# Counting of pairs: turnings, logarithm and clipping of one pair placed among the chunks of the next

## The chip, the cores and the metric

The kernel runs on one core of a Trainium2 chip. The metric is the device time of one execution in microseconds: before the change 9920.33 us, the median of three runs (9914.92 to 9921.78). Engines are called as in the profile: PE (TensorE, PEld its weight loads), DVE (VectorE), ACT (ScalarE), POOL (GpSimd), SP (SyncE, which here only issues DMAs).

## The reference

Four graph layers, one after the other, on one graph of 3125 nodes and 103125 edges (each drawn edge in both directions, and loops). The second layer, three rounds of graph attention, and the third, two graph convolutions, both use only *how often* a source sends to a target:

```python
def _gat_layer(h, src, dst, Ws, Wd, a_s, a_d, bias):
    e = jax.nn.leaky_relu(alpha_s[src] + alpha_d[dst], NEG_SLOPE)
    ...
    alpha = ex / (denom[dst] + EPS)
    out = jax.ops.segment_sum(xs[src] * alpha[:, :, None], dst, num_segments=N)

def gcn_conv(feat, src, dst, W, b):
    ...
    agg = jax.ops.segment_sum(h[src], dst, num_segments=n)
```

So the kernel makes, once, the dense matrix of counts (targets by sources, 3200 x 3200 floats) for the convolutions and the logarithm of it for the attention, where it is added to the scores.

## The kernel before, in words

`group_edges` first sorts the edges by target. Then `count_pairs` (L1062 to L1360), the stage that the change touches, makes both matrices and writes them to DRAM (`c.counts`, `c.logs`), from which the later layers read. The 25 blocks of 128 targets are taken two at a time, as 13 pairs; the last has one block. The loop over groups of 64 edges (`Fori(0, many)`) runs once in every pair of these data.

For one pair:

- SP loads the ids of the sources (`pair_ids`, 2 x 64 KB, L1139). There is one buffer, and the load waits for `ids_free`.
- DVE splits each id in a block (0 to 24) and a place in it (0 to 127) (L1307 to L1316), PE transposes this (L1184, "the split"), DVE copies it (L1321) and compares it with counting rows: `pair_hi_hot` (L1323) and, for a chunk of 16 targets of each block, `pair_lo_hot` (L1327, "a hot"). There are 8 chunks, with two buffers for the hots.
- PE multiplies the two for each target, 32 small products a chunk (L1194), in one of two buffers of PSUM. ACT copies them to `pair_counts` (L1225) and says `kept`.
- Now sources lie on the partitions and targets in the columns. PE turns each of 2 x 25 tiles of 128 x 128 (`turn_counts`, L1175) in 14 "quads" of four tiles (the last of a block has one), with two buffers; ACT copies each quad out (L1236, "an out") and says `moved`. When all 14 are out, ACT issues the DMA of 3.28 MB to `c.counts` (L1240).
- ACT takes the logarithm of `pair_counts` (L1244) and says `logged`; DVE clips it in place (`tell`, L1349) and says `told`; ACT issues the DMA of 3.28 MB to `c.logs` (L1249), on the same queue as that of the counts.

`pair_counts`, `pair_logs` and `pair_turned_sb` have two buffers each, for even and odd pairs. The order on each engine is written out by hand. PE does the chunks of pair p + 1 and then turns pair p. ACT copies the chunks of pair p + 1, copies out the quads of pair p, issues its counts, takes its logarithm and issues the logarithms of pair p - 1. DVE makes the hots of pair p + 1 and clips the logarithm of pair p - 1. On SP nothing but ids is issued here, each as soon as DVE has read the ids before. Meanwhile, up to about 1605 us, POOL gathers rows of x (L1153) for the next stage.

Of the kernel before, what the change touches and what calls it, by code (L numbers as in the profile page):

```python
# [1061 lines left out]
def count_pairs(nc, top, z, c, a):  # L1062
# [8 lines left out]
    with ExitStack() as ctx:  # L1071
# [40 lines left out]
        def each_pair(eng, visit):  # L1112
            visit(0, 0)
            with eng.Fori(0, PAIRS // 2) as two:
                for k in range(2):
                    visit(two * 2 + (k + 1), (k + 1) % 2)
# [6 lines left out]
        with nc.Block() as block:  # L1123

            @block.sync
            def _(sp):
                sp.wait_ge(plan_ready, 1)

                def pair(p, _):
# [13 lines left out]
                each_pair(sp, pair)  # L1143
# [20 lines left out]
            def _(pe):  # L1164
                pe.wait_ge(plan_ready, 1)

                def turn_counts(p, k, parts):
                    many, first = steps(pe, p)
                    pe.wait_ge(kept, (first + many) * CHUNKS_OF + 2)
                    for b in range(parts):  # L1170
                        for t in range(TURNS):
                            q = b * TURNS + t
                            pe.wait_ge(moved, p * (2 * TURNS) + (q + 1))
                            for r in range(4 * t, min(4 * t + 4, NB)):
                                mm = pe.transpose(turned_ps[q % 2][:, r - 4 * t, :], counts[k][:, r, b, :], c.ident[:, :])  # L1175
                            mm.then_inc(turned, 1)

                def pair(p):
                    many, first = steps(pe, p)
                    with pe.Fori(0, many) as g:  # L1180
# [6 lines left out]
                        for u in range(CHUNKS_OF):  # L1187
                            pe.wait_ge(hot_ready, n * CHUNKS_OF + (u + 1))

                            pe.wait_ge(kept, n * CHUNKS_OF + (u + 1))  # L1190
                            for j in range(CHUNK):
                                for b in range(2):
                                    half = slice(b * GROUP, (b + 1) * GROUP)
                                    mm = pe.matmul(chunk_ps[u % 2][:, b, j * NB:(j + 1) * NB], lo_hot[half, u % 2, :, j],  # L1194
                                                   hi_hot[half, :, u * CHUNK + j], start=True, stop=True)
                            mm.then_inc(counted, 1)

                pair(0)
                with pe.Fori(0, PAIRS // 2 - 1) as two:
                    for k in range(2):  # L1200
                        pair(two * 2 + (k + 1))
                        turn_counts(two * 2 + k, k, 2)
                pair(PAIRS - 2)
                turn_counts(PAIRS - 3, 0, 2)
                pair(PAIRS - 1)
                turn_counts(PAIRS - 2, 1, 2)
                turn_counts(PAIRS - 1, 0, 1)

            @block.scalar
            def _(act):  # L1210
# [5 lines left out]
                def pair(p, k, unused=False):  # L1216
                    many, first = steps(act, p)
                    if not unused:
                        act.wait_ge(logged, p + (-1))
                    with act.Fori(0, many) as g:  # L1220
                        n = act.snap(first + g)
                        with act.If(g < 1):
                            for u in range(CHUNKS_OF):
# [3 lines left out]
                                               .rearrange("p b (j h) -> p b h j", h=NB)).then_inc(kept, 1)  # L1227

                def finish(p, k, earlier, parts=2):
                    act.wait_ge(counts_out[k], earlier * 16 + 16)  # L1230
                    for b in range(parts):
                        for t in range(TURNS):
                            q = b * TURNS + t
                            rows = min(4, NB - 4 * t)
                            act.wait_ge(turned, p * (2 * TURNS) + (q + 1))
                            nc.scalar.copy(turned_sb[k][:, b, 4 * t * P:(4 * t + rows) * P],  # L1236
                                           turned_ps[q % 2][:, 0:rows, :]
                                           .rearrange("p r d -> p (r d)")).then_inc(moved, 1)
                    act.wait_ge(moved, p * (2 * TURNS) + (parts * TURNS + 2))
                    act.dma_start(c.counts[bass.ds(p * (2 * P), parts * P), :].rearrange("(b p) i -> p b i", p=P),  # L1240
                                  turned_sb[k][:, 0:parts, :]).then_inc(counts_out[k], 16)

                    act.wait_ge(logs_out[k], earlier * 16 + 16)
                    nc.scalar.activation(logs[k][:, :, 0:parts, :], counts[k][:, :, 0:parts, :], ACT.Ln,  # L1244
                                         bias=few[:, 0:1]).then_inc(logged, 1)

                def tell(p, k, parts=2):
                    act.wait_ge(told, p + 1)
                    act.dma_start(c.logs.rearrange("(h p) j -> p h j", p=P)[:, :, bass.ds(p * (2 * P), parts * P)],  # L1249
                                  logs[k][:, :, 0:parts, :]).then_inc(logs_out[k], 16)  # L1250

                pair(0, 0, unused=True)
                pair(1, 1, unused=True)
                finish(0, 0, 0)
# [16 lines left out]
            def _(v):  # L1271
# [1432 lines left out]
```

## Time and profile before

| | before |
|---|---|
| median of three runs | 9920.33 us |
| the profiled execution | 9917.62 us |
| its span | 9915.7 us |
| busy: PE, DVE, ACT, POOL | 68%, 76%, 57%, 66% |
| mean granted clock of PE | 0.798 of full speed |
| pair counting, first `pair_left` to the last logarithms landed | 1500.91 to 1893.6 us |

The span is what the profiler recorded of one execution; the execution's own time is 1.9 us more. Shares of busy time are means over stages that differ, so a change of one stage is read in the stretch of time where this stage runs, here some 393 us of the span.

### The profile page before, as it was taken

Reading aid. Unit: us, or ns where it says so; the run is one execution under the profiler, and the core shown is the slowest. Engines: PE = TensorE matmul, PEld = TensorE weight load, DVE = VectorE, ACT = ScalarE, POOL = GpSimd, SP = SyncE. Lnnn points to the kernel's source line nnn. Section 1 sums busy time; section 2 is a strip of 40 time slices with the busy share of each in tenths; the row PEclk is TensorE's granted clock in tenths of the full one; section 3 lists DMA queues with packets and bytes.
Section 4 is the critical chain, followed back from the end, with each engine's and each line's share of the span. In section 5 each row is a group of like instructions: output and inputs, shape, how many; then the busy total and the mean of one; then the engine's idle time right before and its main releaser. Section 6 shows DMA issues by size and latency. Waiting matters only on the chain. (4 is left out here: it accounts for less than half of the span.)

```text
span 9915.7 us, 222692 instructions
## 1 busy us (share of the span) xinstructions
PE 6712.3 (68%) x64938; PEld 5428.8 (55%) x64939; DVE 7556.3 (76%) x21630; ACT 5670.4 (57%) x12253; POOL 6538.7 (66%) x5762
## 2 busy tenths in 40 slices
PE   3893896466665666656666668878878867566775
PEld 2892895355554454544545445555555543266665
DVE  9779776577776677776777789989989980278886
ACT  4224226466665566655666659978979960044443
POOL 0777762177776777767777758858858851277776
PEclk8555556678787788877888889999999988788887
DMA  0210115532322323233232322212212226332323
GB/s 20 59 47 12 59 46 191 179 51 52 53 52 45 51 53 52 53 45 51 52 52 53 49 51 60 61 42 54 61 41 61 54 80 228 124 53 54 54 54 50
DMA packets 423323, 633.77 MB, mean 64 GB/s; under 512 B 275624, under 2 KB 332418, under 8 KB 399514
## 3 DMA queue, kind: packets, MB, share of 16 engines
q0 software_dynamic: 192912, 386.73, 19.5%
q1 hardware_dynamic: 162912, 160.51, 5.3%
q10 hardware_dynamic: 67401, 85.32, 2.5%
q8 instruction: 50, 0.82, 0.0%
q14 instruction: 48, 0.39, 0.0%
HBM read 529.07 MB, written 104.66 MB: 64 GB/s over the span
## 5 line engine op out<-in xcount | busy, mean ns | idle before, releaser
L898 POOL DMA_INDIRECT l_land<-table,l_words x3744 | 3595.8, 960 | 1173.7 <-issue 1163.2
L1796 POOL DMA_INDIRECT ell<-gat_stage_pay,gat_stage_at x816 | 1647.5, 2019 | 262.3 <-issue 248.3
L1475 PE MATMUL left_product_ps<-k_w,messageT 128*128 128x128 f32 x5616 | 1042.3, 342 | 528.9 <-ACT messageT L1510 528.9
L1475 PEld LDWEIGHTS left_product_ps<-k_w,messageT 128*128 128x128 f32 x5616 | 878.5, 238 | 735.9 <-ACT messageT L1510 735.9
L1891 ACT COPY gat_probT<-gat_ps 128x512 f32<-128x512 f32 (+1 forms) x2100 | 1017.8, 553 | 99.6 <-PE gat_ps L1836 76.6
L1469 PE MATMUL left_turned_ps<-ident,message 128*128 128x128 f32 x2808 | 564.4, 336 | 735.9 <-DVE message L1601 735.9
L244 POOL DMA_INDIRECT ell<-pay,position x816 | 841.3, 1031 | 292.6 <-issue 283.2
L2347 PE MATMUL rel_ps<-relation_parts,hot 128*128 128x128 bf16 x11328 | 777.5, 239 | 345.1 <-DVE hot L2448 344.0
L2347 PEld LDWEIGHTS rel_ps<-relation_parts,hot 128*128 128x128 bf16 x11328 | 755.2, 109 | 367.7 <-DVE hot L2448 366.5
L1526 ACT ACTIVATE weighed<-kept,l_prob 128x128 f32 x2784 | 889.2, 391 | 59.1 <-ACT l_prob L964 59.1
L1469 PEld LDWEIGHTS left_turned_ps<-ident,message 128*128 128x128 f32 x2808 | 389.2, 174 | 840.3 <-DVE message L1601 838.1
L295 PE MATMUL looked_ps<-count,loT_wide 128*128 (+1 forms) x3264 | 755.7, 384 | 47.4 <-issue 44.2
L1461 PE MATMUL rel_ps<-relation_parts,hotT 128*128 128x256 bf16 x4248 | 776.9, 335 | 2.0 <-ACT hotT L1505 2.0
L1522 ACT ACTIVATE right<-left_product_ps 128x512 f32<-128x512 f32 x702 | 418.2, 596 | 629.5 <-DVE l_score L1662 365.6
L295 PEld LDWEIGHTS looked_ps<-count,loT_wide 128*128 128x128 f32 x3264 | 744.6, 333 | 56.4 <-issue 53.6
L1836 PE MATMUL gat_ps<-ident,gat_logit 128*128 128x128 f32 x3750 | 581.5, 287 | 246.6 <-ACT gat_logit L1883 233.0
L1842 PE MATMUL gat_ps<-gat_probT,h 128*32 128x128 f32 x15000 | 711.8, 282 | 13.8 <-ACT gat_probT L1891 9.7
L1836 PE MATMUL gat_ps<-ident,work 128*128 128x128 f32 x3750 | 578.7, 285 | 183.8 <-ACT work L1883 158.4
L984 DVE TENSOR_REDUCE part<-weighed 128x128 f32<-128x1024 f32 x348 | 666.7, 1916 | 25.6
L353 ACT CAST loT_wide<-loT 128x512 f32<-128x512 bf16 x408 | 251.8, 618 | 700.2 <-PE looked_ps L299 669.5
L1836 PEld LDWEIGHTS gat_ps<-ident,gat_logit 128*128 128x128 f32 x3750 | 410.4, 142 | 412.8 <-ACT gat_logit L1883 264.4
L1592 DVE TENSOR_TENSOR hot<-iota_row,l_words 128x512 bf16<-128x512 f32 x354 | 245.3, 693 | 509.6 <-SPq L867 427.2
(350 smaller groups left out, 15830.2 us busy)
## 6 DMA issues: line engine op xcount, KB each, us to landing
gcn_edges<-counts SPq DMA_DIRECT2D x50, 1600.0 KB, 7.7
l_land<-table,l_words POOLq DMA_INDIRECT x3744
rows<-low_dram SPq DMA_DIRECT2D x34, 1536.0 KB
counts<-pair_turned_sb ACTq DMA_DIRECT2D x12, 3200.0 KB
logs<-pair_logs ACTq DMA_DIRECT2D x12, 3200.0 KB, 18.2
ell<-pay,position POOLq DMA_INDIRECT x816
ell<-gat_stage_pay,gat_stage_at POOLq DMA_INDIRECT x816
l_words<-ell SPq DMA_DIRECT2D x476, 8.0 KB
```

Of the source, the lines that this page charges most:

```text
L244: pool.indirect_dma_start(c.ells[0][:, :], bass.IndirectOffsetOnAxis(ap=position[:, 0, t:t + 1], axis=0), pay[:, t, :], None).then_inc(pla ...
L295: pe.matmul(looked_ps[r % HALVES][:, j, :], loT_wide[:, r % CAST, j, :], count[:, bass.ds(tile + j, 1), :].rearrange("p a n -> p (a n)"), ...
L898: pool.indirect_dma_start(self.land[:, p, s, :], None, table[:, :], bass.IndirectOffsetOnAxis(ap=self.words[:, p, s, 0:1], axis=0)).then_i ...
L1461: mm = pe.matmul(rel_ps[:, pair, :].rearrange("p s d -> p (s d)"), hotT[:, k * (H // 2) + j, :], parts[:, t, :, :].rearrange("p s d -> p ( ...
L1469: mm = pe.transpose(messageT_ps[:, k * H + j, :], message[:, k * H + j, :], c.ident[:, :])
L1475: mm = pe.matmul(right_ps[:, k * H + j, :], messageT[:, k, j, :], k_w[:, :], start=True, stop=True)
L1526: last = nc.scalar.activation(weighed[:, s, :], kept[:, bass.ds(n % 2, 1), s, :].rearrange("p a d -> p (a d)"), ACT.Copy, scale=soft.prob[ ...
L1796: pool.indirect_dma_start(c.ells[1][:, :], bass.IndirectOffsetOnAxis(ap=stage_at[n % 2][:, t:t + 1], axis=0), stage_pay[n % 2][:, t, :], N ...
L1836: mm = pe.transpose(ps[:, q % 4, r * P:(r + 1) * P], logit[t % 2][:, j * P:(j + 1) * P], c.ident[:, :])
L1842: mm = pe.matmul(ps[C * r:C * (r + 1), 4 + t % 2, 0:P], xs[:, 4 * q + r, t * C:(t + 1) * C], probT[:, q % 4 * 4 + r, :], start=(q == 0), s ...
L1891: nc.scalar.copy(probT[:, q % 4 * 4:q % 4 * 4 + rows_of(q), :].rearrange("p r d -> p (r d)"), ps[:, q % 4, 0:rows_of(q) * P]).then_inc(mov ...
L2347: mm = pe.matmul(rel_ps[:, k * H + s, :], hot[:, k, g, s, :], parts[:, g, t, :], start=(g == 0 and t == 0), stop=(g == PARTS - 1 and t == 2))
```

## The change

PE, ACT, DVE and SP get another order; no arithmetic changes.

- PE turns pair p - 1 among the chunks of pair p: after chunks 1, 3, 5 and 7 stand 3, 4, 3 and 4 quads, each group under a branch (`pe.If(g < 1)`).
- ACT copies these quads out behind the copies of the same chunks, and takes the logarithm of pair p - 1 in four pieces (6, 6, 6 and 7 of 25 blocks) behind the copies of chunks 2, 4, 6 and 7. After the pair it issues the counts of p - 1.
- DVE clips the logarithm of pair p - 2 in two pieces, ahead of its third and its sixth hot of pair p, and says `told` after the last hot.
- SP, no longer ACT, issues the DMA of the logarithms, when `told` says so: its row is now the logarithms of pair p, then the ids of pair p + 3.

The diff, cut:

```diff
@@ SP @@
+                def tell(p, k, parts=2):
+                    sp.wait_ge(told, p + 1)
+                    sp.dma_start(c.logs.rearrange("(h p) j -> p h j", p=P)[:, :, bass.ds(p * (2 * P), parts * P)],
+                                 logs[k][:, :, 0:parts, :]).then_inc(logs_out[k], 16)
-                each_pair(sp, pair)
+                for p in range(3):
+                    pair(p)
+                with sp.Fori(0, PAIRS // 2 - 1) as two:
+                    for k in range(2):
+                        tell(two * 2 + k, k)
+                        pair(two * 2 + (k + 3))
+                tell(PAIRS - 3, 0)
+                tell(PAIRS - 2, 1)
+                tell(PAIRS - 1, 0, 1)
...
@@ PE @@
+        def quads_of(u):
+            return range(2 * TURNS * (u // 2) // (CHUNKS_OF // 2), 2 * TURNS * (u // 2 + 1) // (CHUNKS_OF // 2)) if u % 2 else ()
...
-                def turn_counts(p, k, parts):
-                    many, first = steps(pe, p)
-                    pe.wait_ge(kept, (first + many) * CHUNKS_OF + 2)
-                    for b in range(parts):
-                        for t in range(TURNS):
-                            q = b * TURNS + t
+                def turn_quad(p, k, q):
+                    b, t = q // TURNS, q % TURNS
+                    pe.wait_ge(moved, p * (2 * TURNS) + (q + 1))
+                    for r in range(4 * t, min(4 * t + 4, NB)):
+                        mm = pe.transpose(turned_ps[q % 2][:, r - 4 * t, :], counts[k][:, r, b, :], c.ident[:, :])
+                    mm.then_inc(turned, 1)
...
+                            chunk(n, u)
+                            if earlier and quads_of(u):
+                                with pe.If(g < 1):
+                                    for q in quads_of(u):
+                                        turn_quad(p + (-1), 1 - k, q)
...
@@ ACT @@
+        LOG_AT = {u: slice(NB * n // 4, NB * (n + 1) // 4) for n, u in enumerate((2, 4, 6, 7))}
...
+                    if sent is not None:
+                        act.wait_ge(counts_out[1 - k], sent * 16 + 16)
                     with act.Fori(0, many) as g:
...
+                                if sent is not None:
+                                    for q in quads_of(u):
+                                        turn_out(p + (-1), 1 - k, q)
+                                    if u == min(LOG_AT):
+                                        act.wait_ge(logs_out[1 - k], sent * 16 + 16)
+                                    if u in LOG_AT:
+                                        last = log(1 - k, LOG_AT[u])
+                            if sent is not None:
+                                last.then_inc(logged, 1)
+                    if sent is not None:
+                        send(p + (-1), 1 - k)
...
-                        pair(two * 2 + (k + 2), k)
-                        finish(two * 2 + (k + 1), 1 - k, two + k)
-                        tell(two * 2 + k, k)
+                        pair(two * 2 + (k + 2), k, two + k)
...
@@ DVE @@
+        TELL_AT = {2: slice(0, NB // 2), 5: slice(NB // 2, NB)}
...
                         with v.If(g < 1):
                             for u in range(2, CHUNKS_OF):
+                                if earlier and u in TELL_AT:
+                                    tell(p + (-2), k, TELL_AT[u])
                                 v.wait_ge(counted, n * CHUNKS_OF + (u - 1))
                                 hot(u)
+                            if earlier:
+                                v.drain()
+                                v.sem_inc(told, 1)
...
-                        pair(two * 2 + (k + 2), k)
-                        tell(two * 2 + k, k)
+                        pair(two * 2 + (k + 2), k, True)
```

Two places show how the instructions move. The first is SP's row, in the loop over pairs. L1139 before, L1140 now, loads the ids; L1119, L1120 and L1133 before are register loads that find out where they stand. Before:

```order
L1135 ISA
L1139 ISA
L1139 DMA pair_ids<-ell 128x8x16
L1139 ISA
L1139 DMA pair_ids<-ell 128x8x16
L1135 REGISTER_ALU
L1135 COMPARE_AND_BRANCH
L1119 ISA
L1119 TENSOR_LOAD pair_groups
L1119 ISA x2
```

Now:

```order
L1136 ISA
L1140 ISA
L1140 DMA pair_ids<-ell 128x8x16
L1140 ISA
L1140 DMA pair_ids<-ell 128x8x16
L1136 REGISTER_ALU
L1136 COMPARE_AND_BRANCH
L1145 REGISTER_ALU
L1146 ISA
L1146 DMA logs<-pair_logs 128x25x256
L1120 ISA
L1120 TENSOR_LOAD pair_groups
```

Between the ids of two pairs stands now a DMA of logarithms, whose wait (L1145, L1146) is for DVE's `told`.

The second is ACT's row in the loop over pairs: the end of a pair's work before, and a piece behind chunk 1 now (L1260 copies a chunk, L1237 copies a quad out). Before:

```order
L1236 COPY pair_turned_sb<-pair_turned_ps 128x128
L1239 REGISTER_ALU
L1240 ISA
L1240 DMA counts<-pair_turned_sb 128x2x3200
L1244 ACTIVATE pair_logs<-pair_counts,pair_few 128x6400
L1249 ISA
L1249 DMA logs<-pair_logs 128x25x256
```

Now:

```order
L1260 COPY pair_counts<-pair_chunk_ps 128x2x25x16
L1236 ISA
L1237 COPY pair_turned_sb<-pair_turned_ps 128x512
L1236 REGISTER_ALU
L1237 COPY pair_turned_sb<-pair_turned_ps 128x512
L1236 REGISTER_ALU
L1237 COPY pair_turned_sb<-pair_turned_ps 128x512
L1259 REGISTER_ALU
L1260 COPY pair_counts<-pair_chunk_ps 128x2x25x16
L1246 ACT_TABLE_LOAD
L1246 ACTIVATE pair_logs<-pair_counts,pair_few 128x1536
L1259 REGISTER_ALU
```

The logarithm of 6400 columns is now four instructions of 1536 to 1792, with a table load ahead of the first in each pair (and another ahead of the pair's first copy); before, one table load stood ahead of the loop.

## Rows read from the trace of the kernel before

**Rows 1.** Stretch, us; busy PE, PEld, DVE, ACT, POOL; clock; DMA share; GB/s.

```profile
1500.91:1566.20 65.29, 43.14 (x845) 37.77 (x846) 45.66 (x57) 36.38 (x45) 46.28 (x37) 0.59 0.29 82
1566.20:1817.89 251.69, 168.43 (x2760) 142.18 (x2759) 176.65 (x172) 172.62 (x204) 21.93 (x15) 0.65 0.71 246
1817.89:1893.60 75.71, 31.18 (x377) 25.20 (x375) 33.47 (x22) 37.83 (x46) 0.00 (x0) 0.64 0.74 260
```

**Rows 2.** Waits in the nine pairs: us in total, times, longest.

```profile
DVE pair_splitT L1321 <- PE pair_split_ps L1184: 66.2, 9, 8.0
```

**Rows 3.** Timeline of one pair: start, us, engine, line, operation, idle time before.

```profile
1658.39 0.43 PE L1184 MATMUL pair_split_ps<-ident,pair_split 128*128 128x128 f32 x2 [1.36 <-issue]
...
1662.38 2.35 PE L1194 MATMUL pair_chunk_ps<-pair_hi_hot,pair_lo_hot 64*128 64x25 bf16 x64 [3.56 <-DVE pair_lo_hot L1327]
1663.64 2.37 DVE L1327 TENSOR_TENSOR pair_lo_hot<-pair_lo_iota,pair_splitT 128x2048 bf16<-128x2048 bf16 x2 [0.17 <-PE pair_chunk_ps L1194]
...
1670.99 6.82 DVE L1349 SCALAR_TENSOR_TENSOR pair_logs<-pair_logs 128x6400 f32<-128x6400 f32 x1
...
1672.40 0.83 ACT L1225 COPY pair_counts<-pair_chunk_ps 128x800 f32<-128x800 f32 x1 [0.33 <-PE pair_chunk_ps L1194]
...
1674.67 5.24 PE L1175 MATMUL pair_turned_ps<-ident,pair_counts 128*128 128x128 f32 x25 [2.30 <-issue]
...
1677.61 2.71 ACT L1236 COPY pair_turned_sb<-pair_turned_ps 128x512 f32<-128x512 f32 x5 [0.35 <-PE pair_turned_ps L1175]
```

**Rows 4.** Timeline, pair 1: its start, the ids read, its first chunks.

```profile
1516.62 0.17 DVE L1302 COPY pair_left<-pair_degree 128x2 f32<-128x2 f32 x1 [0.42 <-issue]
1517.04 0.23 DVE L1307 TENSOR_SCALAR pair_part<-pair_ids 128x128 int32<-128x128 int32 x1 [0.26 <-issue]
...
1522.99 2.34 PE L1194 MATMUL pair_chunk_ps<-pair_hi_hot,pair_lo_hot 64*128 64x25 bf16 x64 [3.60 <-DVE pair_lo_hot L1327]
```

**Rows 5.** Timeline of ACT: the stage's one table load.

```profile
1545.11 1.28 ACT L1244 ACT_TABLE_LOAD   x1 [0.53 <-ACT pair_turned_sb L1236]
1546.41 5.69 ACT L1244 ACTIVATE pair_logs<-pair_counts,pair_few 128x6400 f32<-128x6400 f32 x1
```

**Rows 6.** First ids, ids of a later pair, DMA 1651 to 1655 (slices 0.1).

```profile
1496.38 3.49 DVE L1297 COPY pair_hi_iota<-iota_rb 128x3200 bf16<-128x3200 bf16 x1 [0.30 <-DVEq L1292]
1498.85 1.09 SPq L1139 DMA_DIRECT2D pair_ids<-ell  x2
...
1651.38 1.04 SPq L1139 DMA_DIRECT2D pair_ids<-ell  x2
...
GB/s 0 0 0 0 0 0 0 0 0 0 0 0 0 0 35 85 69 64 65 106 136 129 107 72 55 90 118 110 60 11 0 0 0 0 0 0 0 0 0 0
DMA packets 2080, 0.13 MB, mean 33 GB/s; under 512 B 2080, under 2 KB 2080, under 8 KB 2080
```

**Rows 7.** Last DMAs of ACT's queue; flow 1866 to 1890 (slices 0.6).

```profile
1856.03 5.63 ACT L1244 ACTIVATE pair_logs<-pair_counts,pair_few 128x6400 f32<-128x6400 f32 x1 [0.47 <-ACT pair_turned_sb L1236]
1856.05 0.45 ACTq L1249 DMA_DIRECT2D logs<-pair_logs  x1
...
1866.63 2.49 ACTq L1240 DMA_DIRECT2D counts<-pair_turned_sb  x1
1874.37 2.96 ACT L1244 ACTIVATE pair_logs<-pair_counts,pair_few 128x3200 f32<-128x3200 f32 x1 [7.76 <-DMA logs<-pair_logs]
...
GB/s 350 348 345 352 350 346 346 352 348 346 346 350 350 530 533 341 341 341 341 343 355 341 350 348 352 345 348 350 352 345 346 352 333 268 353 341 292 288 291 289
```

**Rows 8.** ACT's queue: packets, MB, share; counts 1659 to 1666, logarithms 1668 to 1676.

```profile
q10 hardware_dynamic: 223, 2.85, 100.4%
...
q10 hardware_dynamic: 2667, 2.71, 101.4%
```

**Rows 9.** POOL: two stores waiting for gathers, without counts and beside them.

```profile
1539.54 0.91 POOL L1157 DMA_DIRECT2D table_h<-pair_x_now  x1 [1.89 <-DMA pair_x_now<-in_x,perm]
...
1553.49 0.91 POOL L1157 DMA_DIRECT2D table_h<-pair_x_now  x1 [6.75 <-DMA pair_x_now<-in_x,perm]
```

More of the change, by code:

```diff
@@ L1165, in _, with chunk, pair @@
                 pe.wait_ge(plan_ready, 1)
-                def turn_counts(p, k, parts):
-                    many, first = steps(pe, p)
-                    pe.wait_ge(kept, (first + many) * CHUNKS_OF + 2)
-                    for b in range(parts):
-                        for t in range(TURNS):
-                            q = b * TURNS + t
[L1173 to L1178, printed above, removed]
+                def turn_quad(p, k, q):
[4 more added lines that the diff above has]
+                    mm.then_inc(turned, 1)
+                def chunk(n, u):
+                    pe.wait_ge(hot_ready, n * CHUNKS_OF + (u + 1))
+                    pe.wait_ge(kept, n * CHUNKS_OF + (u + 1))
+                    for j in range(CHUNK):
+                        for b in range(2):
+                            half = slice(b * GROUP, (b + 1) * GROUP)
+                            mm = pe.matmul(chunk_ps[u % 2][:, b, j * NB:(j + 1) * NB], lo_hot[half, u % 2, :, j],
+                                           hi_hot[half, :, u * CHUNK + j], start=True, stop=True)
+                    mm.then_inc(counted, 1)
+                def pair(p, k, earlier=True):
                     many, first = steps(pe, p)
@@ L1187, in pair @@
                         for u in range(CHUNKS_OF):
[L1188 to L1199, printed above, removed]
-                    for k in range(2):
[L1201 to L1207, printed above, removed]
+                            chunk(n, u)
[3 more added lines that the diff above has]
+                                        turn_quad(p + (-1), 1 - k, q)
+                pair(0, 0, earlier=False)
+                with pe.Fori(0, PAIRS // 2) as two:
+                    for k in range(2):
+                        pair(two * 2 + (k + 1), 1 - k)
+                many, first = steps(pe, PAIRS - 1)
+                pe.wait_ge(kept, (first + many) * CHUNKS_OF + 2)
+                for q in range(TURNS):
+                    turn_quad(PAIRS - 1, 0, q)
             @block.scalar
@@ L1214, in _, with turn_out, send, log @@
                     act.sem_inc(done, 16)
-                def pair(p, k, unused=False):
+                def turn_out(p, k, q):
+                    b, t = q // TURNS, q % TURNS
+                    rows = min(4, NB - 4 * t)
+                    act.wait_ge(turned, p * (2 * TURNS) + (q + 1))
+                    nc.scalar.copy(turned_sb[k][:, b, 4 * t * P:(4 * t + rows) * P],
+                                   turned_ps[q % 2][:, 0:rows, :].rearrange("p r d -> p (r d)")).then_inc(moved, 1)
+                def send(p, k, parts=2):
+                    act.wait_ge(moved, p * (2 * TURNS) + (parts * TURNS + 2))
+                    act.dma_start(c.counts[bass.ds(p * (2 * P), parts * P), :].rearrange("(b p) i -> p b i", p=P),
+                                  turned_sb[k][:, 0:parts, :]).then_inc(counts_out[k], 16)
+                def log(k, rows, parts=2):
+                    return nc.scalar.activation(logs[k][:, rows, 0:parts, :], counts[k][:, rows, 0:parts, :], ACT.Ln,
+                                                bias=few[:, 0:1])
+                def pair(p, k, sent=None, again=True):
                     many, first = steps(act, p)
-                    if not unused:
+                    if again and sent is not None:
                         act.wait_ge(logged, p + (-1))
+                    if sent is not None:
+                        act.wait_ge(counts_out[1 - k], sent * 16 + 16)
                     with act.Fori(0, many) as g:
@@ L1227, in pair @@
                                                .rearrange("p b (j h) -> p b h j", h=NB)).then_inc(kept, 1)
[L1229 to L1245, printed above, removed]
@@ L1355, in _ @@
                     for k in range(2):
[L1356 to L1360 removed]
+                        pair(two * 2 + (k + 2), k, True)
+                pair(PAIRS - 1, 0, True)
+                for p in range(PAIRS - 2, PAIRS):
+                    tell(p, p % 2, slice(0, NB)).then_inc(told, 1)
 def attention_over_relations(nc, top, z, c, a, x, h, res, work):
```

46 lines of the change are left out of this document (17 added, 29 removed).

## The prediction

> **What bounds the kernel now.** I read the kernel by stages first. Pair counting takes 392.7 of 9915.7 us, from the first `pair_left` at 1500.91 to the landing of the last logarithms at 1893.6, and falls into three stretches: the first three pairs (65.3 us), nine equal pairs (251.7 us, 27.96 each) and the last pair with what is left over (75.7 us) [rows 1]. No engine is busy for more than 70.2% (DVE) of the nine pairs, and the 16 DMA engines are at 0.71: so waits bound it, and the table of waits says which [rows 2]. VectorE (DVE) waits 66.2 us over nine pairs for the split's transposition on TensorE (PE), since PE does the pair before's turnings first. The timeline of one pair shows the loop [rows 3]: PE's split at 1658.39, chunks from 1662.38 to 1672.4, then 2.30 us of issue, 14 quads of turnings from 1674.67 on (5.24 us for half of them), and the next split. Turnings lie on PE's path; the logarithm (5.63 us on ACT [rows 7]) and its clipping on DVE (6.82 us) lie beside them. The gain to be had is thus the turnings, about 12 us a pair. Below it stands the DMA: each pair writes two matrices of 3.28 MB, which take 8.0 and 9.5 us at the rates that the queue shows [rows 8], so 17.5 us a pair.
>
> **What moves.** Four things, and I follow one pair in the new order from the moment t = 0 when DVE reads its ids.
>
> 1. *Up to the chunks.* In pair 1, whose split waited for nothing, the first chunk came 5.95 us after the ids were read (1517.04 to 1522.99) [rows 4]. Two chunks take 2.35 us [rows 3]: 8.3.
> 2. *DVE's clipping, now in two pieces between the hots.* 3072 of 6400 columns of 6.82 us are 3.3 us. They lie between the second hot (7.1) and the third, which is ready at 11.6. PE's first three quads (25 transpositions in 5.24 us, 0.84 a quad [rows 3]) end at 10.8 and hide there. Chunks 2 and 3: 11.7 to 14.05.
> 3. *ACT's new row.* Copy of chunk 2 (0.83) to 13.8; a table load, 1.28 [rows 5]; a quarter of the logarithm. Whole (5.63) and half (2.96) [rows 7] make 0.83 us per 1000 columns and 0.29 fixed, so 1.57 for 1536 columns: 16.7. Copy of chunk 3: 17.5. Then the outs, 2.71 us for five [rows 3], 0.6 each with the handing over; PE's fourth quad of this round waits for them, so chunks 4 and 5 run from 19.3 to 21.6. The last hot follows chunk 5, then DVE says `told`: 23.2. The second table load of a pair stands before the first copy, where ACT waits anyway: nothing, and 1.28 if that wait goes.
> 4. *What ACT has left:* by the same prices copy 4 and a quarter of the logarithm to 22.9, copy 5 to 23.7, three outs with a quad of PE's between to 25.9; chunk 6 on PE to 26.6, its copy to 27.5, a quarter to 29.1, copy 7 to 29.9, four outs with a quad between to 32.5. Then the counts' DMA is issued, and moves its first bytes 1.0 later [rows 6], at 33.5.
>
> The unmeasured piece is PE's branches. No row shows one on PE. Below: nothing; above: the 1.36 us of issue ahead of a split [rows 3]. Only the two around the second round lie on the path to `told`, so 0 to 2.7 us a pair; I take 0, nearest to DVE's own branch ahead of its third hot, which costs no more than the 0.17 us after PE's signal [rows 3], and keep 30 us over eleven pairs for the range.
>
> [...]
>
> **The term that decides: the ids.** SP used to load the ids of a pair as soon as DVE had read the pair before's (1651.38, a whole pair ahead) [rows 6]. Now SP's row is: wait for `told` of pair p, issue the logarithms of p (3.28 MB), four register loads, then the ids of pair p + 3. DVE says `told` of p at the end of pair p + 2, and the next thing that it does is to wait for the ids of p + 3. So from pair 3 on DVE, PE and ACT stand still until these ids land, and they lie behind 3.28 MB in the same queue. Three rows say what that costs.
>
> - *Order within a queue.* At the end, the logarithms of pair 10 were issued at 1856.05, the counts of pair 12 at 1866.63, on one queue. The logarithms landed at 1874.37, when ACT's wait for them ended; the flow by slices is an even 350 GB/s until then, and the uneven slices that the counts' big packets make (530) come at 1873.8. [...]
> - *Size.* Counts go in packets of 12.8 KB (223 for 2.85 MB in 7 us), logarithms in 1 KB (2667 for 2.71 MB in 8 us), so 3.28 MB take 8.0 and 9.5 us [rows 8]. The ids are 2080 tiny packets, 1.5 us, first bytes 1.0 us after the issue [rows 6].
> - *Sharing between queues.* A gather on POOL's queue that ran beside counts held POOL up for 6.75 us, against 1.89 without [rows 9]. [...] So ids that meet the counts wait until the counts are through.
>
> Now the sum: `told` 23.2, first bytes of the logarithms 24.2, last 33.7, ids from there to 35.2. The counts come in at about 33.5, just ahead of the ids, and take 8.0 us. All is drained at 24.2 + 9.5 + 8.0 + 1.5 = 43.2, and with 0.3 for the signal and the first read the period is **43.5 us** in place of 27.96: nine pairs, +140 us. The work of a pair gets 4.8 us shorter (23.2 for 27.96), and 20.3 us of waiting come on top.
>
> The rest: the first three pairs have their ids early. Pair 0 stays 15.7; pair 1 now carries turnings (about 23), and pair 2's split waits for PE's last quad of pair 1 (about 31): 70 in place of 65.3, +4.7. The tail, counted from the last `pair_left`: 19.8 of waiting for ids, 23.2 of work, then two transfers of logarithms (9.5), one of counts (8.0), the two halves of pair 12 (4.0 and 5.5) and 1.0 to start, 37.5; 80.5 in place of 75.7, +4.8. Together 139.9 + 4.7 + 4.8 = **+149 us**. The profiled execution took 9917.6 us, 2.7 under the median of the three runs; from it the sum gives **10067 us**.
>
> **Rivals.**
>
> - *The ids get in before the counts.* This asks that the counts start 1.7 us later than I reckon, by branches on PE or slower outs. For it: the margin is smaller than the error of a sum of 30 steps. Against: ACT issued a transfer at 1856.05 while its logarithm ran from 1856.03 to 1861.66 [rows 7], so the last quarter doesn't delay it. Period 35.5: 9 x 7.5 = 68, +4.7, tail 72.5 (-3.2): +69, **9987 us**. Cases between it and mine are possible, if some pairs win the race.
> - *The ids don't queue behind the logarithms.* Then they land after 0.5 of issue, 2.4 of register loads (1496.4 to 1498.85) and 2.6 [rows 6], 5.8 after `told` with the signal: period 29.0, +9.4 + 4.7 - 9.7 in the tail: +4, **9922 us**, no change. [...]
> - *Faster: the ids land before DVE asks for them.* One thing decides: the time from `told` to the ids. Under 4.8 us (27.96 - 23.2) a pair gets shorter than now. If it went to nothing and the rounds hid in DVE's own work, 15.7 us of a pair without turnings [rows 1, 4] plus 6.85 of clipping, the period would be 22.6: 9 x 5.4 = 48 less, 8 in the first pairs and 16 in the tail: **9846 us**. Against it stands SP's row itself.
> - That turnings aren't moved at all is excluded by the order of the instructions; that they are moved but not hidden is in my sum (23.2 against DVE's 22.6).
>
> **How the numbers follow.** My case 0.58, the ids ahead of the counts 0.24, no queueing 0.08, faster 0.05, other slower ways 0.05 (branches at their upper bound in every pair, 10097 and more). A measurement of this kernel tells about 0.2%, 20 us, from no change. Faster by more: 0.05. Within: 0.07, nearly all of the third case. Slower: 0.88. The range reaches from under the second case (9987) to above my case with branches at the upper bound (10097), with a margin of some 20 us at both ends for a sum of so many steps: 9965 to 10120.
>
> **What would show it.** Right: SP's ids issued right behind the logarithms, once per pair after `told`; DVE idle before `pair_part` for some 20 us in each of the ten last pairs, put down to the DMA of `pair_ids`; starts of pairs 43 to 44 us apart; PE's wait for issue ahead of turnings gone. The landing of the ids after the last packet of the counts speaks for my case, before their first for the second. Wrong: less than 6 us of idle time before `pair_part`, or starts of pairs under 28 us apart. If `pair_logs` on ACT waits for the DMA of `logs` instead, the mechanism is another buffer, not the ids.

## The result, and the profile after

The changed kernel takes **10081.9 us** (median of eight runs, 10070.8 to 10089.2) against 9918.2 us before (median of eight, 9911.6 to 9923.6): a ratio of 1.0163 with an interval of 1.0152 to 1.0174. It is slower by 164 us. The profiled execution took 10069.6 us, 152 more than that of before.

The stage first. The same three stretches as in [rows 1], cut at the `pair_left` of pairs 0, 3 and 12 and at the landing of the last logarithms (columns as there):

```profile
1501.48:1572.43 70.95, 46.70 (x797) 40.16 (x797) 46.09 (x57) 43.38 (x55) 51.96 (x44) 0.55 0.30 86
1572.43:1955.83 383.40, 196.72 (x2783) 165.71 (x2784) 177.14 (x180) 197.04 (x253) 6.57 (x7) 0.51 0.46 161
1955.83:2035.00 79.17, 33.23 (x406) 27.68 (x403) 33.33 (x22) 37.77 (x47) 0.00 (x0) 0.52 0.69 244
```

Nine pairs take 383.4 us, 42.6 each, where they took 27.96. DVE is as busy as before (177.1 for 176.7 us), so it stands still for 132 us more. The waits on the tile of the ids say for what (of this view the line of the instruction, then DVE's idle time before it by what ended it, us and times):

```profile
L1332 DVE TENSOR_SCALAR pair_part<-pair_ids x13: 226/227/231, 1502.5 to 1973.3; 128x128 int32<-128x128 int32 x13
...
  DMA pair_ids<-ell: 172.9, 11
```

Eleven times, about 16 us each; before, DVE waited for ids once, 0.8 us. The wait of DVE for the split, 66.2 us in [rows 2], is down to 7.3. The timeline of one pair of the loop (start, us, engine, line, operation, idle time before and what ended it), to be read against [rows 3]:

```profile
1763.26 0.23 DVE L1332 TENSOR_SCALAR pair_part<-pair_ids 128x128 int32<-128x128 int32 x1 [17.35 <-DMA pair_ids<-ell]
...
1769.90 3.35 DVE L1323 SCALAR_TENSOR_TENSOR pair_logs<-pair_logs 128x3072 f32<-128x3072 f32 x1
...
1776.57 1.28 ACT L1246 ACT_TABLE_LOAD   x1
1776.87 3.62 DVE L1323 SCALAR_TENSOR_TENSOR pair_logs<-pair_logs 128x3328 f32<-128x3328 f32 x1
1777.87 1.57 ACT L1246 ACTIVATE pair_logs<-pair_counts,pair_few 128x1536 f32<-128x1536 f32 x1
...
1785.78 0.40 SPq L1146 DMA_DIRECT2D logs<-pair_logs  x1
...
1791.30 3.45 SPq L1140 DMA_DIRECT2D pair_ids<-ell  x2
...
1794.70 0.38 ACTq L1242 DMA_DIRECT2D counts<-pair_turned_sb  x1
...
1805.50 0.23 DVE L1332 TENSOR_SCALAR pair_part<-pair_ids 128x128 int32<-128x128 int32 x1 [16.43 <-DMA pair_ids<-ell]
```

Read it from the three issues, two by SP and one by ACT. `told` lets the logarithms go at 1785.78, 22.5 us after the ids were read. The ids are issued 5.5 us later. The counts follow at 1794.70. And DVE gets its ids 19.7 us after the logarithms were issued. What the DMA engines did meanwhile (40 equal slices of 1788 to 1808 us):

```profile
GB/s 340 352 342 354 344 350 354 336 354 313 346 356 340 350 346 254 297 143 477 412 412 463 437 412 463 412 437 437 411 411 411 411 411 237 0 0 0 0 0 0
```

The flow is an even 350 GB/s (1 KB packets of the logarithms) to 1795.5 and some 420 (the big packets of the counts) from 1797 to 1804.6. In the dip between them the ids move. Two shorter stretches show by queue who moved what (packets, MB, share; q1 is SP's queue, q10 ACT's), 1796 to 1798 us and 1798 to 1804 us:

```profile
q1 hardware_dynamic: 1990, 0.26, 84.7%
q10 hardware_dynamic: 32, 0.41, 48.3%
...
q10 hardware_dynamic: 199, 2.55, 99.3%
q1 hardware_dynamic: 172, 0.01, 2.0%
```

So the ids set out ahead of the counts: in the first two microseconds SP's queue moves 1990 packets, 1855 of them small, most of the ids' 2080. The counts' first packets move at 1797.0, and from 1798 on SP's queue moves 172 small packets in six microseconds, about one for each big one of the counts. That last tenth holds DVE up: the last small packets move 0.3 us after the last of the counts, at 1804.9, and DVE reads the ids at 1805.50.

Two measures serve for all runs below: the **period**, the mean of the last nine distances between starts of `pair_part`, when DVE reads ids (27.97 before, 42.2 now; the 42.6 above, taken between `pair_left`, holds one longer pair of 47.1), and the **stage**, from the first `pair_left` to the load of the next stage (`x<-table_h`, SP). The stage was 394.6 us and is 534.6: +140. So 12 of the 152 us, or 24 of the 164, lie outside the stage, where no instruction was changed.

### The profile page after: what moved, and what is told of

Its sections match the earlier page's. It is cut to its first block and busy times, and to the rows that moved or that the text cites. A ratio compares the mean times of both kernels' runs of the same rounds, so it can differ in the third digit from the quotient of the medians.

```text
span 10067.8 us, 222761 instructions
## 1 busy us (share of the span) xinstructions
PE 6746.0 (67%) x64938; PEld 5464.5 (54%) x64939; DVE 7588.8 (75%) x21641; ACT 5699.0 (57%) x12314; POOL 6533.1 (65%) x5762
## 3 DMA queue, kind: packets, MB, share of 16 engines
q0 software_dynamic: 192912, 386.73, 19.3%
## 5 line engine op out<-in xcount | busy, mean ns | idle before, releaser
L1684 DVE CUSTOM_DVE_ANT_0 product<-right,left_now 128x128 f32<-128x128 f32 x2784 | 642.7, 288 | 8.6
```

## The experiments

Ratios are to the kernel before on the same chip. It takes 9869 to 9876 us on the chips of these runs, so that ratios, not times, are to be compared with the result above. The first four runs take the stage apart, the four with drains look for what lies outside it, and the last three ask what was to be gained.

| run | period in the loop, us | stage, us | ratio (95%) |
|---|---|---|---|
| before | 27.97 | 394.6 | 1 |
| the change | 42.2 | 534.6 | 1.0163 (1.0152 to 1.0174) |
| change, ids ahead of the wait for `told` | 32.0 | 428.7 | 1.0050 (1.0036 to 1.0063) |
| change, ids behind `told`, ahead of the logarithms | 31.9 | 429.0 | 1.0051 (1.0036 to 1.0066) |
| change, counts a pair later | 34.8 | 457.7 | 1.0080 (1.0065 to 1.0096) |
| before, with SP's row of the change | 41.3 | 522.6 | 1.0131 (1.0115 to 1.0146) |
| before, six drains on DVE | 27.9 | 395.6 | 1.0024 (1.0010 to 1.0039) |
| before, eight drains on DVE | 28.0 | 396.2 | 1.0000 (0.9991 to 1.0009) |
| change, ten drains on DVE | 42.3 | 536.4 | 1.0143 (1.0128 to 1.0159) |
| change, two drains on DVE | 42.2 | 534.8 | 1.0138 (1.0122 to 1.0153) |
| before, no register loads ahead of turnings | 25.75 | 370.9 | 0.9972 (0.9962 to 0.9982) |
| the same, split among the turnings | 25.4 | 367.1 | 0.9965 (0.9952 to 0.9978) |
| change, ids early, split early | 28.25 | 387.4 | 1.0012 (1.0003 to 1.0021) |

### Is it the ids' place behind the logarithms?

```diff
                     for k in range(2):
-                        tell(two * 2 + k, k)
                         pair(two * 2 + (k + 3))
+                        tell(two * 2 + k, k)
```

> The changed kernel with one thing undone: SP issues the ids of pair p+3 ahead of the logarithms of pair p, so that they neither stand behind the wait for told nor behind 3.28 MB in SP's queue. Theory (the ids behind the logarithms cost the time): DVE's 172.9 us of waiting for ids in 11 places falls to under 10 us. Then PE decides: its last quad ends 30.7 us after the ids are read, the next split follows about 1.5 us later, and it stands 1.4 us behind the reading of the ids, so the starts of pairs are 30 to 31 us apart in place of 42.2, and the time is 9925 to 9960 us, still a little over that of before. Rival (the transfers themselves, or ACT's wait for the buffer of the logarithms, bound it, and the ids only wait with them): ACT's or DVE's wait for DMA takes the place of the one removed, pairs stay over 38 us apart, and the time stays over 10040 us.

The period falls from 42.2 to 32.0 us, somewhat above what was expected, and DVE's eleven waits for ids to one of 0.8: 10.2 us a pair were the ids. With them early the next wait shows (waits of eight pairs: us in total, times, longest):

```profile
DVE pair_splitT L1346 <- PE pair_split_ps L1207: 56.6, 8, 7.6
```

It is the wait of [rows 2] again, 7.1 us a pair for 7.4. PE's last quads now end a pair as its turnings did, and between them and the next first chunk lies the same row of steps:

```profile
1674.09 0.75 ACT L1237 COPY pair_turned_sb<-pair_turned_ps 128x512 f32<-128x512 f32 x2 [0.72 <-PE pair_turned_ps L1187]
...
1676.81 0.68 PE L1207 MATMUL pair_split_ps<-ident,pair_split 128*128 128x128 f32 x2 [2.54 <-issue]
...
1681.05 2.36 PE L1197 MATMUL pair_chunk_ps<-pair_hi_hot,pair_lo_hot 64*128 64x25 bf16 x64 [3.56 <-DVE pair_lo_hot L1352]
```

### The queue, or the wait for `told`?

SP waits for `told` as in the change, but issues the ids before the logarithms and not after them.

```diff
-                def tell(p, k, parts=2):
+                def tell(p, k, parts=2, then=None):
                     sp.wait_ge(told, p + 1)
+                    if then is not None:
+                        pair(then)
...
-                        tell(two * 2 + k, k)
-                        pair(two * 2 + (k + 3))
+                        tell(two * 2 + k, k, 2, two * 2 + (k + 3))
```

> The changed kernel, but once told has come SP issues the ids of pair p+3 first and the logarithms of pair p behind them. The ids still wait for told, but stand behind nothing in the queue. Theory (it is the queue, not the wait for told): the ids land about 5 us of register loads and 2.6 us of transfer after told, 7 to 8 us, while PE still has 8 us of chunks and turnings to do, so pairs are 30 to 32 us apart and the time is within 25 us of the kernel with the ids first, 9930 to 9980 us. Rival (the wait for told is what costs): pairs stay over 38 us apart, over 10040 us.

The same time as with the ids first. DVE waits 3.6 us for them (39.5 us in eleven times), and this hides in the wait for PE. So waiting for `told` cost nothing by itself (31.9 for 32.0 us a pair); standing behind 3.28 MB did (42.2).

### The counts between

The change, with the counts of a pair issued a pair later, behind the first copy, so that none is under way when the ids come.

```diff
+                                if sent is not None and again and u == 0:
+                                    send(p + (-2), k)
...
-                    if sent is not None:
-                        send(p + (-1), 1 - k)
```

> The changed kernel, with ids behind told and the logarithms as changed, but ACT issues the counts of a pair one pair later, behind its first copy, so that they don't meet the ids. Theory (small packets get through only when the counts are done): the ids land right behind the logarithms, about 12 us after told in place of 20, pairs are 34 to 36 us apart, the time is 10000 to 10035 us. Rival (the ids wait for the logarithms alone, the counts don't matter, or the logarithms become slower beside the counts in their new place): pairs stay 41 us or more apart, over 10060 us.

From the issue of the logarithms to the reading of the ids it is now 12.2 us, for 19.7 in the change. These 7.5 us are the counts, which hold small packets up as I had read from the gather of [rows 9], and the rest is the queue behind the logarithms: the wait for ids is 95.9 us in eleven times, 8.7 each. In the pair of these 12.2 us the logarithms are issued at 1745.48, ACT's queue moves no packet from 1745 to 1758 us, and all small packets of SP's queue (2096 under 512 bytes) move from 1755.8 to 1757.3: with no counts under way the ids take some 1.5 us behind the logarithms, as they do in [rows 6].

### SP's row alone

The kernel before, with nothing changed but who issues the logarithms, and when: SP, ahead of the next ids (the whole of the change's SP row).

```diff
@@ SP @@
-                each_pair(sp, pair)
+                for p in range(3):
+                    pair(p, p % 2)
+                with sp.Fori(0, PAIRS // 2 - 1) as two:
+                    for k in range(2):
+                        tell(two * 2 + k, k)
+                        pair(two * 2 + (k + 3), 1 - k)
...
@@ ACT @@
                         finish(two * 2 + (k + 1), 1 - k, two + k)
-                        tell(two * 2 + k, k)
```

> The kernel before with one part of the change alone: SP issues the logarithms, when told says so, ahead of the ids of pair p+3; turnings, logarithm and clipping stay where they were. Theory (SP's new row alone costs the time): DVE gets the ids 12 to 20 us after told, where its split waited 8.5 us for PE before, so pairs are 33 to 40 us apart in place of 27.96 and the time is 9970 to 10030 us. Rival (the loss comes from the turnings among the chunks, SP's row is hidden): within 20 us of before.

The row costs +128 us of stage with everything else as before, more than I expected: the period is 41.3. The table of waits, here of eight pairs, gives it away:

```profile
DVE pair_part L1312 <- DMA pair_ids<-ell: 164.7, 8, 23.9
```

The other parts of the change cost 4.0 us a pair by themselves (32.0 for 27.97), but only 0.9 on top of SP's row (42.2 for 41.3), because `told` comes nearly as late without them: in one pair of this run the logarithms go 21.4 us after the ids are read, and the next ids are read 20.1 us after that (22.5 and 19.7 in the change). Here the ids do come behind the counts: from 1834 to 1838 us 142 small packets of SP's queue move beside 142 of ACT's, and from 1838 to 1840, as the counts end, 1894.

### What lies outside the stage

The change, the three runs made of it so far and the last run below, all with its rows of PE, ACT and DVE, lost 12 to 24 us more than their stage did; the one with SP's row alone did not. Their DVE has six instructions more ahead of the later layers. So I put six drains, which run once, into the kernel before:

```diff
+                for _ in range(6):
+                    v.drain()
                 v.sem_inc(plan_ready, 1)
```

> The kernel before with six drains ahead of DVE's pair counting, which run once; from there on each instruction of DVE's program stands as far from its start as in the changed kernel, and nothing else differs. Theory: the 10 to 20 us that the kernels with the changed rows of DVE and PE lose outside the stage come from where DVE's later instructions stand. Then the attention's products on DVE are busy for 642 us in place of 623 and the last layer's hots for 295 in place of 283, as in the changed kernel, and the time is 5 to 20 us above before. Rival: they come from the other rows or are scatter. Then products and hots stay at 623 and 283, and the ratio is 1.000.

Six idle instructions cost 17 us by the medians (9893.4 for 9876.1 us), and the stage is the same (395.6). The ratio of 1.0024 holds one run of 9977 us among twelve; without it the means would be at 1.0016. What they do is seen where nothing was edited. The first two lines are of before, the next two of the change and the last two of the six drains (groups of DVE by line: count, busy us, mean ns of one, idle time before): products of the first attention, and hots of the last layer.

```profile
L1662 DVE CUSTOM_DVE_ANT_0 product<-right,left_now 128x128 f32<-128x128 f32 x2784 | 623.4, 288 | 8.5
L2448 DVE TENSOR_SCALAR hot<-kind_line,kind_of 128x512 bf16 (+1 forms) x944 | 283.4, 361 | 2.2 <-ACT kind_line L2383 2.2
```

```profile
L1684 DVE CUSTOM_DVE_ANT_0 product<-right,left_now 128x128 f32<-128x128 f32 x2784 | 642.7, 288 | 8.6
L2470 DVE TENSOR_SCALAR hot<-kind_line,kind_of 128x512 bf16 (+1 forms) x944 | 295.0, 373 | 2.2 <-ACT kind_line L2405 2.2
```

```profile
L1664 DVE CUSTOM_DVE_ANT_0 product<-right,left_now 128x128 f32<-128x128 f32 x2784 | 642.8, 289 | 8.6
L2450 DVE TENSOR_SCALAR hot<-kind_line,kind_of 128x512 bf16 (+1 forms) x944 | 295.1, 374 | 2.2 <-ACT kind_line L2385 2.2
```

The same instructions, as many of them, each 288 ns, but busy for 19.3 us more in sum: laid end to end they would be 802 us, and they overlap less. The six drains reproduce the change's rows to 0.1 us. These two groups are not what the time is lost by, though: beside the run without register loads on the same chip, the first attention is as long (3725.9 and 3725.7 us from the first weight load of its `hotT` products to the last), and the second layer, from the first to the last of `gat_probT`, is 11 us longer (2279.7 for 2269.0).

Then eight drains in the kernel before, and ten and two in the change, by the same edit with `range(8)`, `range(10)` and `range(2)`:

> The kernel before with eight drains at the place where six were, which run once. Theory: it is not the number of instructions or the drains' own time that cost 17 us with six, but where the later ones come to stand within a block of eight. Then eight drains cost nothing: products 623 us, hots 283, ratio 0.9990 to 1.0010. Rival: more instructions ahead cost more, or blocks are of sixteen or more: products 640 or more, or ratio 1.002 and above.

> The changed kernel with ten drains at the same place of DVE's row: its six instructions more and these make sixteen, so that DVE's later instructions stand as in the kernel before, a block of eight or of sixteen further on. Theory: the change's loss is 140 us in the stage and 12 to 24 us by this shift. Then products 623, hots 283, and the ratio falls from 1.0163 to 1.014 to 1.015, while the stage stays at 534 us. Rival: the rest of the loss comes from PE's shorter code or the changed rows themselves: products 623, ratio still 1.016 or more.

> The changed kernel with two drains at the same place: six and two make eight. By blocks of eight as with ten drains: products 623, hots 283, ratio 1.014 to 1.015. By blocks of sixteen or more: products 640 or another value, ratio 1.016 or above.

The times are as "blocks of eight" has them: eight drains cost nothing where six cost 17 us, and with two or ten more the change is at 1.014, which is its stage alone (140 of 9918), though the interval with ten still meets that of the change. The rows are not. With eight drains the products are back at 624.4, but DVE is idle before them for 26.7 us in place of 8.5, and the hots stay at 295.2; with ten and two in the change it is the same (idle for 27.3 and 26.8, hots at 296.5 and 295.5). Beside the run with SP's row alone, on the same chip, eight drains make the first attention shorter (3714.8 for 3724.4 us) and the second layer longer (2280.9 for 2271.4). So two effects cancel, and nothing has been put back. The traces of all these runs bear it out. The second layer takes 2268.7 to 2271.4 us in the three kernels with DVE's row of before and 2276.3 to 2290.7 in the eight where it is shifted; the first attention takes 3723.6 to 3725.7 in those three, and 3714.8 to 3720.7 with two, eight or ten drains. That the place of DVE's later instructions moves the time is shown; the sizes, some 10 us a layer either way, rest on one execution of each kernel. By which rule it does, and whether eight means anything in it, stays open.

### What was to be gained

The forecast started from 12 us of turnings a pair on PE's path. Two edits of the kernel before look at what else lies there. The first drops the two register loads and the wait for `kept` ahead of the turnings; the second chunk's own wait has already covered it, and the wait stays ahead of the last pair's.

```diff
                 def turn_counts(p, k, parts):
-                    many, first = steps(pe, p)
-                    pe.wait_ge(kept, (first + many) * CHUNKS_OF + 2)
                     for b in range(parts):
```

> The kernel before without the two register loads and the wait for kept ahead of the turnings (the second chunk's own wait has covered it). Theory: the 2.3 us of issue ahead of the turnings are these loads; the gap falls under 0.8, the period from 27.96 to 26.0 to 26.4, and the time by 18 to 24 us (ratio 0.9976 to 0.9982). Rival: the gap is ACT's copy of the last chunk, which ends 1.1 us after the chunk, or ACT's row takes over at once: gap above 1.5 or first out as late as before, period above 27.2, 0 to 9 us.

The 2.30 us of issue in [rows 3] were those loads, since the wait dropped with them is one that the second chunk has already passed. The timeline now has the quads behind the last chunk with no idle time before them:

```profile
1660.06 2.35 PE L1192 MATMUL pair_chunk_ps<-pair_hi_hot,pair_lo_hot 64*128 64x25 bf16 x64 [0.18 <-DVE pair_lo_hot L1327]
1662.34 5.70 PE L1173 MATMUL pair_turned_ps<-ident,pair_counts 128*128 128x128 f32 x25
```

The period is 25.75 us, a little under the 26.0 to 26.4 expected, and the stage falls by 24.

The second, on top of it, transposes the next pair's split ahead of the twelfth quad:

```diff
+                            if ahead is not None and q == 11:
+                                split_of(ahead)
...
                     with pe.Fori(0, many) as g:
                         n = pe.snap(first + g)
+                        with pe.If(g > 0):
+                            split_of(n)
```

> The kernel before as in the run without register loads ahead of the turnings, and PE transposes the split of the next pair ahead of its twelfth quad, not after the last. Theory: what was to be gained was the wait from the split to the first chunk (4.0 us), not the turnings; DVE makes the next hots while PE still turns, the first chunk follows the last quad by PE's register loads (2 us), and the bound becomes ACT's row, where the logarithm now stands in the way of the first copy: period 24.5 to 25.5, 30 to 40 us under before (ratio 0.996 to 0.997). Rival: the logarithm (5.6 us) ahead of the first copy takes back all of it: period 26 or more, nothing gained over the run without loads.

A period of 25.4, at the upper end of what was expected, and 3.8 us of stage over the run before it. The timeline says why not more:

```profile
1672.74 5.67 ACT L1252 ACTIVATE pair_logs<-pair_counts,pair_few 128x6400 f32<-128x6400 f32 x1 [0.60 <-ACT pair_turned_sb L1244]
...
1674.13 2.24 PE L1198 MATMUL pair_chunk_ps<-pair_hi_hot,pair_lo_hot 64*128 64x25 bf16 x64 [2.29 <-DVE pair_lo_hot L1335]
...
1678.70 1.55 ACT L1233 COPY pair_counts<-pair_chunk_ps 128x800 f32<-128x800 f32 x2 [0.30 <-ACT pair_logs L1252]
1679.64 2.17 PEld L1198 LDWEIGHTS pair_chunk_ps<-pair_hi_hot,pair_lo_hot 64*128 64x128 bf16 x64 [3.39 <-issue]
1679.68 2.24 PE L1198 MATMUL pair_chunk_ps<-pair_hi_hot,pair_lo_hot 64*128 64x25 bf16 x64 [3.31 <-ACT pair_counts L1233]
```

The first chunks now come 3 us sooner (6.1 us after the ids are read, for 9.1) and meet ACT's logarithm, which used to run beside the split: PE waits 3.31 us for the copy. This kernel is the fastest of the study, at 0.9965 (0.9952 to 0.9978); by their intervals it can't be told from the one without register loads.

The last run gives the change the early ids and the split ahead of its last four quads.

```diff
                         for u in range(CHUNKS_OF):
                             chunk(n, u)
+                            if u == CHUNKS_OF - 1:
+                                with pe.If(n < all_groups - 1):
+                                    split_of(n + 1)
                             if earlier and quads_of(u):
```

> The changed kernel with its ids ahead of the logarithms, and PE's split of the next pair right behind chunk 7, ahead of the last four quads. Theory: with the ids early its period (32.1) is PE's last quads, then register loads, split and hots in a row; with the split early the first chunk comes 2.5 us sooner: period 29 to 30, ratio to before 1.002 to 1.0035. So turnings among chunks lose even then, by the quads' waits for ACT's pieces of the logarithm. Rival: ACT's row or the clipping between the hots bounds it: period above 31, ratio above 1.004. Other rival: the rounds hide as meant, period under 27.5, ratio under 1.0.

The period is 28.25 us, better than the 29 to 30 expected, and the stage is 387.4, 7 under before; the kernel still comes out at 1.0012, some 19 us more than its stage, as the other kernels with DVE's shifted instructions do (its products are busy for 642.4 us). In the stage, turnings among the chunks, with ids and split early, save less than the removal of two register loads.

## Why the prediction came out as it did

The sign was right, and so was what decides, the ids in SP's queue; 10067 was forecast and 10081.9 measured, inside the range. That the number is so near is in part luck: one step went another way to nearly the same end, and two misses have opposite signs. Its steps, one by one:

- **The term that decides** (ids behind the logarithms and the counts, period 43.5): measured 42.2, and nine pairs cost +132 by their `pair_left`, not +140. The parts of it were tried one at a time: queue, counts and `told`. The ids' 1.5 us behind the counts fell away, as they end with them.
- **The race of ids and counts went the other way.** The counts were to come in just ahead of the ids, at 33.5 us for 33.7. The counts moved first at 33.7, since their issue came earlier (31.4 for 32.5) but their first packets 2.3 us behind it, for the 1.0 taken. The ids moved from about 33.0 on, when the logarithms were through. No row of before has the rate at which small packets move beside the counts; [rows 9] has one gather that waited longer. In the change 172 small packets moved beside 199 of the counts in six microseconds, and the last of the ids 0.3 us after the last of the counts. By a rough estimate the margin was small: some 1300 small packets were through when the counts came in, and 450 went in each 0.2 us before that, so with counts 0.3 to 0.4 us later all the ids would have been through, which is the rival's 35.5.
- **The way to `told`**: 22.5 us to the issue of the logarithms for 23.2 forecast. The clipping between the hots and the logarithm's pieces took what their rows had said (3.35 and 3.62 us; 1.57).
- **Register loads on SP**: mis-sized. I took 0.5 of issue and 2.4 of loads from the logarithms to the ids, by rows at the stage's start; in the loop it is 5.5. It cost nothing, as the queue behind the logarithms ended later.
- **PE's branches**, taken at 0 with 2.7 as the bound: in the pair shown above the next chunk, at 1787.80, waits 0.33 us for issue behind a group of quads. So the bound was far too high, and 0 near enough.
- **The rest of the stage**: first pairs 70.95 for 70, tail 79.2 for 80.5. The stage is +140 for the +149 forecast.
- **What failed**: that nothing changes outside the stage. It was assumed without a sentence. It was worth 12 us of the profiled execution and 24 of the medians; the stage was forecast 9 too long, so that the two misses nearly cancel in the profiled execution. The run with six drains shows that DVE's later instructions, shifted by as many places, cost 17 us by themselves.
- **The rivals.** Ids ahead of the counts (period 35.5) is what the run with the counts a pair later makes of the kernel, 34.8. No queueing (29.0) supposed that the ids then cost no more than their own way; with that, the run with ids behind `told` has 31.9, since PE's last quads had been left out of that rival. The faster case (22.6) needed more than early ids for the same reason: with ids and split early the period is 28.25.

The sum used 1.28 us for a table load and nothing behind it. It is the same in the loop: the load at 1776.57 ends at 1777.85, and the logarithm starts at 1777.87.

The sum also has the ids start only when the logarithms ahead of them in SP's queue are through. They did, but for the last few: issued from 1791.30 on, they moved not one small packet until 1796.2, 4.9 us where [rows 6] has 1.0, while SP's queue moved 1603 packets of 1 KB; in the next 0.8 us 1308 small packets moved beside the last 67 of 1 KB. In the trace of before ACT's queue shows the same twice: from 1856.0 to 1864.0 us, with the logarithms of [rows 7] issued, it moves 246 packets of the counts ahead of them and none of 1 KB, and from 1866.0 to 1873.6, with the last counts issued at 1866.63, 2585 packets of 1 KB and none of 12.8. And ids ahead of or behind the logarithms in one queue differ by 10.2 us a pair.

## What to carry to other kernels

Before moving a transfer to a queue, list what is issued behind it there, and who waits for that: 128 KB of ids behind 3.28 MB cost 10 us in each pair. Look at an engine's "issue" gaps before reordering its work: two register loads for a wait that was already covered cost 24 us here, and their removal beat every rearrangement but its own extension. And when a stage gains or loses less than the whole kernel does, look at unchanged lines of later stages: in this kernel six idle instructions were worth 17 us, 0.2%.

## What the runs showed of the hardware that was not expected

- The time of unchanged loops moved with the number of instructions ahead of them in DVE's program: 2784 products busy for 623.4 or 642.8 us, and by the medians 17 us more with six drains, 2 with eight.
- Small packets (the ids', 64 bytes) beside another queue's big ones (the counts', 12.8 KB) moved about one for one for most of the time: 172 of SP's queue beside 199 of ACT's from 1798 to 1804 us of the change, and 142 beside 142 from 1834 to 1838 us of the run with SP's row alone. In the counts' first microsecond, from 1797 to 1798, it was still 547 beside 32, and ahead of the counts some 450 had gone in 0.2 us. So the last tenth of 128 KB was held until 3.28 MB were through.
- PE's mean granted clock was 0.51 of full speed in the nine pairs, where it had been 0.65 [rows 1]; PE stood idle for some 13 us in each pair before the split. Two chunks took 2.36 us, as before (2.35), with the clock at 0.50 both times (1768.9 to 1771.2 now, 1662.4 to 1664.7 before). The split's two transpositions took 0.69 us in all nine pairs (clock 0.50 from 1764.6 to 1765.4), where they took 0.43 in seven of the nine before (clock 1.00 from 1658.3 to 1658.9): these 0.3 us a pair are all the loss on the path that I can see beside the lower clock.
